# Mask of every fourth attention head: added to the bias by VectorE, with no mask product on TensorE

**Profiler page.** One profiled execution on the slowest core, in us unless ns is written; L12 is line 12 of the kernel. 1 busy time (PEld: TensorE's weight loads), 2 busy tenths in 40 slices (PEclk: granted clock), 3 DMA queues, 4 the chain that ended last, 5 costly groups with the idle time before them and its releaser, 6 DMA issues.

```text
span 1395.7 us, 34678 instructions
## 1 busy us (share of the span) xinstructions
PE 1319.4 (95%) x11184; PEld 1161.9 (83%) x11184; DVE 1083.7 (78%) x3799; ACT 1089.8 (78%) x3250; POOL 860.3 (62%) x979
## 2 busy tenths in 40 slices
PE   3779999999999999999999999999999999999985
PEld 3668888888888888888888888888888888888875
DVE  4677877777877778787777787777878777788758
ACT  2767888877888877788887788887778878778863
POOL 1216666766666766666676666676666667666653
PEclk8999999999999999999999999999999999999998
DMA  8665654555555456565456565545656554556510
GB/s 193 185 156 146 183 149 146 136 162 154 175 158 163 144 136 166 154 184 148 147 140 159 156 172 160 164 132 147 165 152 184 151 156 132 156 164 162 163 51 16
DMA packets 231108, 211.69 MB, mean 152 GB/s; under 512 B 29552, under 2 KB 230416, under 8 KB 230928
## 3 DMA queue, kind: packets, MB, share of 16 engines
q1 hardware_dynamic: 230448, 209.08, 53.7%
q10 hardware_dynamic: 480, 0.39, 0.2%
HBM read 150.68 MB, written 8.39 MB: 114 GB/s over the span
## 4 chain that ended last, share of the span: by engine, by line
PE 46%; POOL 16%; DVE 14%; issue 12%; ACT 8%; DMA 2%; SPq 1%; POOLq 0%; ACTq 0%; DVEq 0%
PE M L516 20%; POOL g_hl L446 8%; PE pT L559 7%; PE M L671 4%; PE pS L549 4%; PE pS L547 4%; DVE bias L1155 4%; POOL x2b L439 3%; ACT Pb L891 3%; PE pCtx L577 3%; POOL th L443 2%; DVE qk L1031 2%; POOL rs L397 2%; ACT th L930 2%; DVE th L1217 2%
## 5 line engine op out<-in xcount | busy, mean ns | idle before, releaser
L891 ACT ACTIVATE Pb<-bias,nmax 128x256 f32<-128x256 f32 x1024 | 510.8, 503 | 118.9 <-DVE nmax L1155 117.8
L1155 DVE CUSTOM_DVE_ANT_0 bias<-pS,bias 128x256 f32<-128x256 f32 x1024 | 390.3, 418 | 82.8 <-PE pS L549 74.4
L559 PE MATMUL pT<-ident,Pb 128*128 128x128 f32 x2048 | 311.1, 275 | 8.6 <-ACT PT L863 4.4
L549 PE MATMUL pS<-Ks,Qs 128*128 128x256 f32 x1024 | 304.3, 379 | 0.0
L559 PEld LDWEIGHTS pT<-ident,Pb 128*128 128x128 f32 x2048 | 235.5, 141 | 15.5 <-issue 5.9
L549 PEld LDWEIGHTS pS<-Ks,Qs 128*128 128x128 f32 x1024 | 198.7, 194 | 17.5
L547 PE MATMUL pS<-mneg,ident_b 128*128 128x512 bf16 x512 | 197.9, 386 | 12.6 <-DMA Ks<-qk 8.3
L863 ACT ACTIVATE PT<-pT 128x512 f32<-128x512 f32 x352 | 205.7, 585 | 0.0
L516 PE MATMUL M<-w_hl,g_hl 128*128 128x256 f32 x1488 | 195.9, 283 | 10.1 <-POOL g_hl L446 10.1
L516 PE MATMUL M<-hT,w_hl 128*128 128x256 f32 x1512 | 201.9, 283 | 2.5 <-DVE hT L1320 2.0
L891 ACT ACTIVATION_READ_ACCUMULATOR Pb<-bias,nmax 128x1 f32 x1024 | 196.3, 192 | 0.0
(11 more groups left out here) (220 smaller groups left out, 2351.2 us busy)
## 6 DMA issues: line engine op xcount, KB each, us to landing
bias<-fside SPq DMA_DIRECT2D x256, 512.0 KB, 4.8
Qs<-qk SPq DMA_DIRECT2D x381, 64.0 KB, 2.9
Ks<-qk SPq DMA_DIRECT2D x381, 64.0 KB, 2.9
src<-x SPq DMA_DIRECT2D x32, 256.0 KB, 5.3
out<-u SPq DMA_DIRECT2D x31, 256.0 KB, 5.2
mask_w<-mask SPq DMA_DIRECT2D x32, 64.0 KB, 4.6
PT<-W SPq DMA_DIRECT2D x1, 1024.0 KB, 8.3
grids<-B_grid SPq DMA_DIRECT2D x3, 256.0 KB, 5.5
```

Of the source, the lines that this page charges most:

```text
L549: last = mm(pS[n % 2][:, t, :], Qs[:, hd // 2, t * P:(t + 1) * P], Ks[:, hd, :], start=False, stop=(t == NT - 1))
L559: last = nc.tensor.transpose(pT[n % 2][:, k, t * P:(t + 1) * P], Pb[:, n % P_RING, t, k * P:(k + 1) * P], ident[:])
L891: act.activation(Pb[:, n % P_RING, t], bias[:, n // GROUP % 2, n % GROUP, t], ACT.Exp, scale=-1.0, bias=nmax[:, n, t:t + 1], accum_out=sum ...
L1155: dve.tensor_tensor_reduce(out=bias[:, n // GROUP % 2, n % GROUP, t], in0=pS[n % 2][:, t], in1=bias[:, n // GROUP % 2, n % GROUP, t], scal ...
```

**Starting point.**

| | before |
|---|---|
| time, median of 3 | 1396.49 us (1394.38 to 1397.39) |
| the profiled execution | 1397.45 us, span 1395.7 us |
| PE busy (matmuls) | 1319.4 us, 95% |
| DVE (VectorE) busy | 1083.7 us, 78% |
| ACT (ScalarE) busy | 1089.8 us, 78% |
| POOL (GpSimd) busy | 860.3 us, 62% |
| mean granted TensorE clock | 0.988 of full speed |

**Computes.**

```python
x = _ln(src) * (1.0 + scale) + shift
q, k, v = ...                       # x @ W + b, 16 heads of 16
scores = jnp.einsum('bhqd,bhkd->bhqk', q / math.sqrt(HEAD_DIM), k)
scores = scores + attention_bias
scores = jnp.where(src_mask, -jnp.inf, scores.astype(jnp.float32))
probs = jax.nn.softmax(scores, axis=-1)
ctx = jnp.einsum('bhqk,bhkd->bhqd', probs, v)
x = x + (ctx @ Wo + bo)
h = _ln(x) * g2 + beta2
ff = _gelu2(h @ W1 + b1) @ W2 + b2  # _gelu2(x) = x * sigmoid(1.702 x)
f = x + ff
# then: f_new = f + dt * (-grad(A f) + 0.5 * grad2(B f)), max(f_new, 0)
```

**Patch.** For the heads 3, 7, 11 and 15 (the last of each group of four) TensorE no longer multiplies the mask into `pS`; its first Q, K product starts the tile. VectorE adds the mask to both halves of that head's bias in SBUF, in place, one step pair earlier: at the beginning of steps 4, 12, 20 and 28, ahead of its work on the scores of heads 2, 6, 10 and 14. It is one operation on 128 x 512 elements (f32 + bf16, f32 out), four per sequence, 128 in all. The other twelve heads are as before.

```diff
+MASK_ON_DVE = [3, 7, 11, 15]
...
                 hd = head_of(n)
-                mm(pS[n % 2][:], ident_b[:], mneg[:, par], start=True, stop=False)
+                by_dve = n in MASK_ON_DVE
+                if not by_dve:
+                    mm(pS[n % 2][:], ident_b[:], mneg[:, par], start=True, stop=False)
                 for t in range(NT):
-                    last = mm(pS[n % 2][:, t, :], Qs[:, hd // 2, t * P:(t + 1) * P], Ks[:, hd, :], start=False, stop=(t == NT - 1))
+                    last = mm(pS[n % 2][:, t, :], Qs[:, hd // 2, t * P:(t + 1) * P], Ks[:, hd, :],
+                              start=by_dve, stop=(by_dve or t == NT - 1))
                 last.then_inc(s_S, 1)
...
                 for h in range(2 * H):
                     n = h // 2
+                    if h % 2 == 0 and att and n + 1 in MASK_ON_DVE:
+                        dve.wait_ge(ld_bias[(n + 1) // GROUP], i * 32 + 32)
+                        dve.wait_ge(s_mneg, i + 1)
+                        masked = bias[:, (n + 1) // GROUP % 2, (n + 1) % GROUP]
+                        dve.tensor_tensor(masked, masked, mneg[:, par], ALU.add).then_inc(s_masked, 1)
                     if h % 2 == 0 and att:
                         dve.wait_ge(s_S, i * H + n + 1)
+                        if n in MASK_ON_DVE:
+                            dve.wait_ge(s_masked, i * len(MASK_ON_DVE) + MASK_ON_DVE.index(n) + 1)
```

More of the change, by code:

```diff
@@ L198, in build @@
         s_v = sem("s_v"); s_vev = sem("s_vev")
-        s_mneg = sem("s_mneg")
+        s_mneg = sem("s_mneg"); s_masked = sem("s_masked")
         s_u2h = sem("s_u2h"); s_u2l = sem("s_u2l"); s_u1l = sem("s_u1l")
```

**Predicted.** It took TensorE's own work and two latency loops as equally binding. Additions of 1.8 us less 0.2 us gained, cut for slack to 1.15 us over 31 sequences, added 36 us: 1432 us, 1400 to 1452 in 8 of 10 cases.

**Outcome.** Run time went up by 13.6%.

| | before | after |
|---|---|---|
| time, median | 1395.66 us | 1584.28 us |
| ratio to before | | 1.1356, 95% interval 1.1333 to 1.1379 |
| span of the profiled execution | 1395.7 us | 1579.2 us |
| mean granted TensorE clock | 0.988 | 0.96 |

The changed kernel is 189 us slower. The forecast was 1432 us, with 1400 to 1452: the side was right and the size missed by a factor of five.

A forecast was written before the change was run, and what follows sets the result against it.

The forecast's parts named there:

- two latency loops through the other engines: TensorE's two stops, 0.36 us for normalised x and 0.34 us for GELU's low half, end loops as binding as TensorE's work.
- removed products gain only about 0.2 us: Of four mask products, 0.9 us a sequence, only head 3's lies where TensorE leads the chain: about 0.22 us gained.
- The addition at step 4 is absorbed: VectorE's addition at step 4 falls ahead of a VectorE wait and adds nothing to the sequence.
- The additions at steps 12, 20 and 28 lie on the path: These VectorE additions delay the chain: +0.65 us at step 12, +0.65 at step 20, about +0.5, less surely, at step 28.
- An addition costs 0.65 us: Price of one VectorE addition on 128x512 elements, taken from the nearest row, L1021, at 0.69 us.
- The additions and the gain: Additions' 1.8 us less the removed products' 0.2 us: at most 1.6 us more a sequence.
- slack in the GELU loop: At step 28, slack before the last GELU half that GpSimd waits for may take part of the addition's 0.5 us.
- The discount: Allowance for slack that lowered the added time from at most 1.6 to 1.15 us a sequence.

**Why the side was right and the size was not.**

**The main cause.** VectorE's addition read both of its inputs from SBUF while GpSimd was working on SBUF, and the two engines waited for each other. An addition took 1.21 us on average (0.68 with GpSimd idle; 1.38, 1.75 and 1.13 in the three places that matter), on a path with hardly any slack, and behind the longer stops of TensorE its granted clock fell on top. With the mask replaced by a PSUM tile of the same size, so that the addition had one SBUF input, it took 0.68 us everywhere, and the kernel took 1465.18 instead of 1584.28 us: 119 of the 189 us of the loss (about 30 of them are the clock's, by the run with the stop filled). Nearly all of the remaining 70 us is the additions' own 0.6 us each, in three places of a sequence, and a longer normalisation.

Point by point (the additions stand at steps 4, 12, 20 and 28 of the 32 of a sequence, ahead of VectorE's work on heads 2, 6, 10 and 14):

- *TensorE is full, yet two latency loops through the other engines bind, so that removed products gain only about 0.2 us of their 0.9 us a sequence.* Right in what is gained. With the four products left out and nothing added the kernel took 1390.7 us against 1396.65, 0.19 us a sequence. With the products kept and the additions made it took 1590.32 us. On the chain of waits of the kernel before, TensorE stands for 19.8 of the 41.15 us of a sequence (612.25 to 627.19 and 632.73 to 637.55), though it is busy 95% of the time. The 0.9 us itself was too high: without the four products TensorE's stops grew by only 0.24 us a sequence, so that they were worth 0.43 us together.
- *The addition at step 4 is absorbed.* Right: it takes 0.68 us, beside a GpSimd that is idle when it starts, and the chain of waits passes through TensorE at that time.
- *The additions at steps 12, 20 and 28 lie on the path.* Right, all three. The sequence in three stretches, in us, by where each begins (before from 612.25, with one SBUF input from 687.27, with the change from 686.32 us):

| stretch | before | one SBUF input | the change |
|---|---|---|---|
| TensorE's 24 products of GELU, to head 6's bias operation (holds step 12) | 14.96 | 15.55 | 17.98 |
| from there through the norm, to TensorE's transposes of x | 5.52 | 5.93 | 5.94 |
| from there through GELU, to the next 24 products (holds steps 20 and 28) | 20.67 | 21.86 | 23.81 |
| sum | 41.15 | 43.34 | 47.73 |

- *An addition costs 0.65 us.* This is the step that failed. The price came from another VectorE operation with two SBUF inputs, the one that splits the transposed x (0.69 us), but beside that one GpSimd ran only two-column operations. The trace of the kernel before held the warning: the split of Q and K, two SBUF inputs again, took 0.98 us at 638.63 while GpSimd ran from 638.36 to 640.75, and its mean over the kernel was 832 ns for the work of 0.69 us. Even its cast, with one SBUF input, took 1.16 us at 611.32, where a GpSimd operation ran until 612.20, and 0.42 us at 638.18 (VectorE first, then GpSimd):

```profile
611.32 1.16 DVE L1029 CAST qk<-qkf 128x512 fp32r<-128x512 f32 x1
...
638.63 0.98 DVE L1031 TENSOR_TENSOR qk<-qkf,qk 128x512 fp32r<-128x512 f32 x1
```

```profile
610.92 1.28 POOL L446 TENSOR_TENSOR g_hl<-th,g_hl 128x512 fp32r<-128x512 f32 x1 [1.06 <-ACT g_hl L936]
...
638.36 0.71 POOL L443 TENSOR_SCALAR th<-th 128x512 f32<-128x512 f32 x1 [1.21 <-ACT th L930]
639.04 1.71 POOL L482 TENSOR_TENSOR tt<-tt,u 128x508 f32<-128x508 f32 x1
```

The price had to be read with GpSimd's timeline of each place beside it. The Trainium skill, "SBUF — State Buffer", section "SBUF: two separate sides", says of a VectorE operation with two SBUF inputs and a GpSimd operation that reads SBUF that whichever starts first keeps the port pair for its whole instruction and the other fully blocks. By that rule, the trace agrees: three additions end 0.55 us after the GpSimd operation that was running.

- *The additions and the gain make 1.6 us a sequence, and slack in the GELU loop leaves 1.15 of it.* Wrong, and a smaller miss. With additions of 0.68 us the sequence grew by 2.2 us: three times 0.6, and 0.4 because the delay moved the small GpSimd operations of the norm under VectorE's split of x (0.37 and 0.66 us instead of 0.19 and 0.19). The discount had no row behind it; what was taken for slack did not show: the stretch with the additions of steps 20 and 28 grew by 1.19 us for two times 0.6. So with an addition that costs what the forecast had said, the kernel took 1465.18 us, above the range as well.
- *The clock was not in the sum.* TensorE's stop before the last GELU products grew from 0.33 to 1.97 us, and in 19 of 30 sequences the granted clock fell to half (1.2 GHz) behind it: 24 products in 4.62 instead of 3.10 us, at the head of a stretch in which TensorE leads. Filling that stop with 14 products of zeros brought the kernel from 1584.28 to 1553.99 us.

So the change adds 6.6 us to the sequence shown (6.1 us on average, 47.27 against 41.15, as the slow clock does not strike in all): the three additions push the next VectorE operation back by 1.30, 1.67 and 1.05 us (4.0 in all, of which some 1.8 would be theirs with one SBUF input and 2.2 is waiting for GpSimd), the slower clock 1.5, the last low half of GELU on GpSimd 0.45 (1.72 instead of 1.27 us), and the norm loop 0.4. It is not an addition that blocks this GpSimd operation: it now starts 0.10 us behind VectorE's split of Q and K (732.28 and 732.18 us), which in the kernel before came after it. The other 0.2 us fit a VectorE operation of two SBUF inputs on 128 x 4 elements ahead of step 12: it takes 0.62 us on the chain of waits of the changed kernel and 0.24 us in the run with one SBUF input; that it makes up the 0.2 us is argued, as no run removed it.

**What to carry to other kernels.**

Price a VectorE operation by its inputs and by what GpSimd does at that moment, not by its size alone: with both inputs in SBUF beside a busy GpSimd, 0.68 us became 1.1 to 1.8 us, and GpSimd paid too; one input in PSUM avoided it, while a cast with its only input in SBUF waited as well. An engine that is 95% busy is not thereby the limit: leave its work out once and see, since here products priced at 28 us gave 6. And when a loop through other engines grows, ask how long TensorE will stand: a stop can cost its length and then the clock behind it. Filling one stop is no cure for the others: with the longest filled, the clock still fell behind another in six sequences.

**What the runs showed of the hardware.**

- A VectorE addition of 128 x 512 with one PSUM input took 0.676 to 0.692 us in all 128 cases, next to a GpSimd that was busy 60% of the time; with two SBUF inputs it took 0.678 to 1.780 us.
- The blocking goes both ways and touches small operations: a two-column GpSimd operation took 0.66 us instead of 0.19 beside VectorE's split of x.
- A VectorE cast of 128 x 512 with one input, in SBUF, waited too: 1.16 us where a GpSimd operation was running, 0.42 us where the cast came first.
- The granted clock fell from 2.4 to 1.2 GHz behind TensorE stops of 1.94 to 1.98 us in 19 sequences of the changed kernel, and behind stops of 1.96 to 1.98 us in five others it did not (as at 1067.40 us). In the remaining six it fell behind the stop of 1.54 to 1.57 us for VectorE's first GELU half, which in the other sequences it did not. The length of the stop alone did not decide in these rows. With one SBUF input, stops of 1.06 and 1.59 us in a sequence went by at full clock.
